# Two layers of cross-attention and FFN: layer 0's maxima turned in f32, weights rounded by Abs and a clamp, two loads and some work reordered

### What is the reference?

```python
# x (16, 256, 256), ctx (16, 256, 192), f32; 16 heads of 16
x = x + xattn0(layernorm(x), ctx, q_w, q_b, kv_w, kv_b, proj_w, proj_b)
x = x + ffn0(layernorm(x), w_gate, w_up, w_down)
x = x + xattn1(layernorm(x), ctx, mask, Wq, Wkv)
x = x + ffn1(layernorm(x), ternary_weight, bias, act_scale)

def xattn0(x, cond, ...):
    q = x @ q_w + q_b;  k, v = split(cond @ kv_w + kv_b)
    attn = softmax(q * 0.25 @ k.T)           # per head
    return (attn @ v) @ proj_w + proj_b

def fp4_quant_dequant(x):                    # blocks of 16
    scale = maximum(max(abs(xb)) / 6, 1e-12)
    xn = xb / scale
    return GRID[searchsorted(MID, abs(xn))] * sign(xn) * scale   # 0, .5, 1, 1.5, 2, 3, 4, 6

def ffn0(x, w_gate, w_up, w_down):           # 256 -> 704 -> 256
    lin = lambda x, w: einsum('bsk,nk->bsn', fp4_quant_dequant(x), fp4_quant_dequant(w))
    return lin(silu(lin(x, w_gate)) * lin(x, w_up), w_down)
```

### What does the change do?

- Layer 0's maxima are no longer split before the turn. TensorE turns the f32 maxima as soon as four pairs are done; ScalarE writes the high f16 part from the bank, VectorE the low part (`max_lo`), and each goes into the stack by a DMA of its own. Layer 1 keeps the split ahead of the turn.
- The rounding numbers of all three weights are now a ScalarE Abs with scale 2^22 into bf16 and a VectorE clamp from below, in place. The exponential, and VectorE's two operations for the down weight, are gone.
- The scaled weights alternate between two buffers, and Pool scales the up weight ahead of gate's grid.
- The up load moves from ScalarE's queue to SyncE's, behind the first sequence's stacks and ahead of the second's; the down load goes ahead of the first maxima's rows.
- VectorE takes the up weight's block maxima and its scale around the second pair of heads, clamps in between, and converts the masks behind the outputs of the first sequence.

```diff
--- before.py
+++ after.py
...
 GROUP = (4, 4)
 
 
-STEP_AT = (1.8, 4.2)
-STEP_EXP = math.log(2.0) / (STEP_AT[1] - STEP_AT[0])
+STEP_LOW = 1.5 * 2.0 ** 22
 LAG = (7, 7)
 PIECES = 4
 
...
 
         wf0 = sb("wf0", [P, IC * C])
         wf1 = sb("wf1", [P, IC * C])
+        wf = (wf0, wf1)
         w_step = sb("w_step", [P, IC * C], BF16)
-        step_bias = sb("step_bias", [P, 1])
 
         xn = sb("xn", [P, I])
         mag = sb("mag", [P, I], BF16)
...
 
         stack = {w: per_batch(f"{w}_stack", [P, NP, N], F16) for w in "qk"}
         v_aug = [per_batch(f"v_aug{l}", [P, T, H, HB]) for l in (0, 1)]
-        negmax = [per_batch(f"negmax{l}", [P, T, 2, NP]) for l in (0, 1)]
-        m_parts = [per_batch(f"m_parts{l}", [P, NP // GROUP[l], T, 2, 2, GROUP[l]], F16) for l in (0, 1)]
-        m_T = [per_batch(f"m_T{l}", [4 * GROUP[l], NP // GROUP[l], N], F16) for l in (0, 1)]
+        negmax = [per_batch(f"negmax{l}", [P, NP // GROUP[l], T, 2, GROUP[l]]) for l in (0, 1)]
+        m_parts = per_batch("m_parts1", [P, NP // GROUP[1], T, 2, 2, GROUP[1]], F16)
+        m_T = per_batch("m_T1", [4 * GROUP[1], NP // GROUP[1], N], F16)
+        m_rows = [per_batch(f"m_rows_{c}", [2 * GROUP[0], NP // GROUP[0], N], F16) for c in ("hi", "lo")]
         probs = sb("probs", [P, 8, T * N])
         oT = sb("oT", [P, 4, N])
         rsum = per_batch("rsum", [P, T, H])
...
                     values(l, (m - 3) // NP, (m - 3) % NP // 2)
 
             def max_t(l, b, f):
-                pe.wait_ge(sem(f"m_parts_ready{l}{b}"), f + 1)
-                transpose16(f"M{l}{b}{f}", [m_parts[l][b][:, f, t].rearrange("p j c h -> p (j c h)")
-                                            for t in range(T)], 4 * GROUP[l])
+                name = f"M{l}{b}{f}"
+                if l == 0:
+                    for h in range(2 * GROUP[0] * f, 2 * GROUP[0] * (f + 1)):
+                        wait_read(pe, f"S0{b}{h}")
+                    take_bank(pe, name)
+                    for t in range(T):
+                        last = nc.tensor.transpose(bank_of(name)[0:2 * GROUP[0], t * P:(t + 1) * P],
+                                                   negmax[0][b][:, f, t].rearrange("p j h -> p (j h)"), ident[:, :])
+                    filled(last, name)
+                    return
+                pe.wait_ge(sem(f"m_parts_ready{b}"), f + 1)
+                transpose16(name, [m_parts[b][:, f, t].rearrange("p j c h -> p (j c h)")
+                                   for t in range(T)], 4 * GROUP[1])
 
             def o_rows(l, b, busy=0):
 
...
                                      parts["q"][1][:, part, j, t * P:(t + 1) * P]).then_inc(sem("q1_stack1"), 16)
 
             def load_max(l, b, f):
+                g = GROUP[l]
+                if l == 0:
+                    sp.wait_ge(sem(f"m_hi{b}"), f + 1)
+                    for c in range(2):
+                        if c == 1:
+                            wait_read(sp, f"M{l}{b}{f}")
+                        rows = slice(SROW + c, SROW + c + HROW + 1, HROW)
+                        sp.dma_start(stack["q"][b][rows, f * g:(f + 1) * g, :], m_rows[c][b][:, f, :]
+                                     ).then_inc(sem(f"m_stack{l}{b}{f}"), 16)
+                    return
                 wait_read(sp, f"M{l}{b}{f}")
-                g = GROUP[l]
                 for j in range(2):
                     row = j * HROW + SROW
                     sp.dma_start(stack["q"][b][row:row + 2, f * g:(f + 1) * g, :],
-                                 m_T[l][b][j * 2 * g:(j + 1) * 2 * g, f, :]).then_inc(sem(f"m_stack{l}{b}{f}"), 16)
+                                 m_T[b][j * 2 * g:(j + 1) * 2 * g, f, :]).then_inc(sem(f"m_stack{l}{b}{f}"), 16)
 
             def store(t, b):
                 wait_read(sp, f"LF{t}{b}")
...
             load("gate", nat["gate"][0:I - whole, IC - 1, :], w_gate[whole:I, :])
             fill_stack("k", 0, 0)
             fill_first_query()
+            load("up", nat["up"][:, 0:IC - 1, :], w_up[0:whole, :].rearrange("(c p) n -> p c n", p=P))
+            load("up", nat["up"][0:I - whole, IC - 1, :], w_up[whole:I, :])
             fill_stack("k", 0, 1)
             fill_stack("q", 0, 1)
-            load_max(0, 0, 0)
             sp.wait_ge(sem("down_padded"), 1)
             load("down", nat["down"][:, :, 0:I], w_down.rearrange("(c p) n -> p c n", p=P))
+            load_max(0, 0, 0)
             load("pj", w_pj[:, :, :], proj_w.rearrange("(c p) n -> p c n", p=P))
             load("q1", w_q1[:, :, :], wq1_t.rearrange("(c p) n -> p c n", p=P))
             load("t", nat_t[:, :, :], wt_t.rearrange("(c p) n -> p c n", p=P))
...
             def weight_abs(n):
 
                 act.wait_ge(sem("w_xn_ready"), (n + 1) * PIECES)
-                nc.scalar.activation(w_step[:, :], wf0[:, :], ACT.Abs).then_inc(sem("w_abs"), 1)
-
-            def weight_exp(n):
-
-                act.wait_ge(sem("step_bias_set"), 1)
-                act.wait_ge(sem("w_abs"), n + 1)
-                nc.scalar.activation(w_step[:, :], w_step[:, :], ACT.Exp, bias=step_bias[:, 0:1], scale=STEP_EXP
-                                     ).then_inc(sem("w_step_ready"), 1)
+                if n > 0:
+                    act.wait_ge(sem("w_grid_ready"), n * PIECES)
+                nc.scalar.activation(w_step[:, :], wf[n % 2][:, :], ACT.Abs, scale=2.0 ** 22
+                                     ).then_inc(sem("w_abs"), 1)
 
             def copy_o(l, b, half):
                 r = round_of(l, b)
...
                                      ).then_inc(sem("o_bank_read"), 1)
 
             def copy_max(l, b, f):
-                copy(f"M{l}{b}{f}", m_T[l][b][:, f, :], bank_of(f"M{l}{b}{f}").bitcast(F16)[0:4 * GROUP[l], 0:N])
+                name = f"M{l}{b}{f}"
+                if l == 0:
+                    wait_filled(act, name)
+                    nc.scalar.activation(m_rows[0][b][:, f, :], bank_of(name)[0:2 * GROUP[0], 0:N], ACT.Copy,
+                                         scale=1.0 / MSC).then_inc(sem(f"m_hi{b}"), 1)
+                else:
+                    copy(name, m_T[b][:, f, :], bank_of(name).bitcast(F16)[0:4 * GROUP[1], 0:N])
 
             def magnitudes(cols):
                 magnitude[0] += 1
...
             parts_hi("q", 0, 1)
             load("kv1", w_kv1[0:CK, :, :], wkv1_t.rearrange("(c p) n -> p c n", p=CK))
             values_in(0, 0)
-            whole = I // P * P
-            load("up", nat["up"][:, 0:IC - 1, :], w_up[0:whole, :].rearrange("(c p) n -> p c n", p=P))
-            load("up", nat["up"][0:I - whole, IC - 1, :], w_up[whole:I, :])
             load("pb", pb[:, :], proj_b.partition_broadcast(P))
+            weight_abs(0)
             values_in(0, 1)
-            weight_abs(0)
-            weight_exp(0)
             values_in(1, 0)
             parts_hi("k", 1, 0)
             parts_hi("k", 1, 1)
             attend(0, 5)
             attend(0, 6)
+            weight_abs(1)
             values_in(1, 1)
-            weight_abs(1)
-            attend(0, 7)
-            weight_exp(1)
-            for n in range(8, 12):
+            for n in range(7, 12):
                 attend(0, n)
             for n, p, k in ((12, 0, 0), (13, 0, 1), (14, 1, 0), (15, 1, 1)):
                 weight_part(0, p, k)
                 attend(0, n)
-            for n in range(16, 20):
+            attend(0, 16)
+            weight_abs(2)
+            for n in range(17, 20):
                 attend(0, n)
             transposed("OX0", 0)
             for n, k in ((20, None), (21, 0), (22, 1)):
...
 
                 src = nat[name][:, :, :].rearrange("p c n -> p (c n)")
                 pool.wait_ge(sem("w_inv_ready"), n + 1)
-                if n > 0:
-
-                    pool.wait_ge(sem("w_grid_ready"), n * PIECES)
+                if n > 1:
+
+                    pool.wait_ge(sem("w_grid_ready"), (n - 1) * PIECES)
                 for i in range(PIECES):
-                    nc.gpsimd.tensor_tensor(b3(piece(wf0, i)), b3(piece(src, i)), rep(blocks(w_inv[n], i)), ALU.mult
-                                            ).then_inc(sem("w_xn_ready"), 1)
+                    nc.gpsimd.tensor_tensor(b3(piece(wf[n % 2], i)), b3(piece(src, i)), rep(blocks(w_inv[n], i)),
+                                            ALU.mult).then_inc(sem("w_xn_ready"), 1)
                 if n == 0:
 
                     pool.wait_ge(sem("w_xn_ready"), PIECES)
...
 
                     pool.wait_ge(sem("w_q_ready"), n * PIECES)
                 for i in range(PIECES):
-                    nc.gpsimd.tensor_tensor(piece(wf0, i), piece(wf0, i), piece(w_step, i), ALU.add
+                    nc.gpsimd.tensor_tensor(piece(wf[n % 2], i), piece(wf[n % 2], i), piece(w_step, i), ALU.add
                                             ).then_inc(sem("w_rounded"), 1)
                 for i in range(PIECES):
                     pool.wait_ge(sem("w_rounded"), n * PIECES + i + 1)
```

(69 more changed lines are left out.)

### What does the profiler show before the change?

How to read it: one execution, slowest core, us unless ns; L and a number is a source line. 1 busy time by engine, 2 the same in 40 slices (tenths; PEclk the granted TensorE clock), 3 DMA queues, 4 the chain that set the end, 5 groups by cost and what they waited for, 6 DMA issues and landing times.

```text
span 176.0 us, 3493 instructions; the slowest of 8 cores (172.3 to 176.0 us)
## 1 busy us (share of the span) xinstructions
PE 144.8 (82%) x1280; PEld 100.2 (57%) x1280; DVE 128.9 (73%) x272; ACT 80.1 (45%) x154; POOL 61.5 (35%) x86
## 2 busy tenths in 40 slices
PE   5789999693879679988988989998999697885512
PEld 5668877471334345865856677787878453342300
DVE  2176598989987935974998877586777759776592
ACT  1124364119679876723632331461012378878300
POOL 8050617878999899600240034004010000001010
PEclk9999999969699999999999999999999969999955
DMA  4975788085000030300000000011001200000011
GB/s 91 221 219 127 149 194 167 4 221 155 2 4 6 2 89 4 77 16 0 0 0 0 0 6 0 0 47 46 0 15 37 45 2 4 2 7 0 2 60 60
DMA packets 14195, 9.14 MB, mean 52 GB/s; under 512 B 3745, under 2 KB 13729, under 8 KB 14178
## 3 DMA queue, kind: packets, MB, share of 16 engines
q1 hardware_dynamic: 11616, 6.63, 15.2%
q10 hardware_dynamic: 2562, 2.30, 5.2%
HBM read 5.18 MB, written 0.52 MB: 32 GB/s over the span
## 4 chain that ended last, share of the span: by engine, by line
PE 43%; issue 21%; DVE 17%; POOL 9%; ACT 4%; DMA 4%; SPq 0%; ACTq 0%; DVEq 0%; POOLq 0%
PE banks L464 9%; PE banks L269 7%; DVE negmax L1171 6%; PE banks L235 5%; PE banks L254 5%; PE banks L291 4%; DMA w_kv<-in_L_xattn_kv_b 3%; ACT probs L786 3%; PE banks L328 3%; PE banks L309 2%; PE banks L263 2%; POOL wf L990 2%; POOL w_grid L994 2%; DVE w_amax L1145 2%; POOL w_quantized L1003 2%
## 5 line engine op out<-in xcount | busy, mean ns | idle before, releaser
L1171 DVE TENSOR_REDUCE negmax<-banks 128x2 f32<-128x512 f32 x64 | 40.4, 683 | 10.5 <-PE banks L291 10.5
L786 ACT ACTIVATE probs<-banks 128x512 f32<-128x512 f32 x64 | 34.0, 601 | 11.6 <-PE banks L309 11.5
L464 PE MATMUL banks<-ident 128*128 128x128 f16 x380 | 28.5, 236 | 2.0 <-POOL ident L1032 2.0
L464 PEld LDWEIGHTS banks<-ident 128*128 128x128 f16 x380 | 25.5, 107 | 6.0 <-issue 3.3
L269 PE MATMUL banks<-w_gu,f_qT 128*128 128x352 f32 x64 | 20.1, 462 | 0.7 <-ACT f_qT L703 0.7
L328 PE MATMUL banks<-probs,v_aug 128*32 128x256 f32 x256 | 18.1, 402 | 2.0 <-ACT oT L819 1.0
L291 PE MATMUL banks<-k_stack,q_stack 48*128 48x256 f16 x128 | 13.0, 285 | 7.2 <-ACT probs L786 3.5
L269 PEld LDWEIGHTS banks<-w_gu,f_qT 128*128 128x128 f32 x64 | 11.8, 190 | 6.8 <-ACT f_qT L703 1.2
L309 PE MATMUL banks<-q_stack,k_stack 50*128 50x256 f16 x128 | 12.7, 287 | 3.3 <-DVE negmax L1171 2.5
L959 POOL TENSOR_TENSOR rstd_L<-var_eps_L,minus_half 128x2 f32<-128x2 f32 x2 | 1.4, 696 | 38.6 <-DVE var_eps_L L1092 38.6
L1015 POOL TENSOR_TENSOR hq<-h_grid,h_scale 128x704 f32<-128x704 f16 x4 | 5.7, 1413 | 25.6 <-DVE h_grid L76 25.6
(11 more groups left out here) (131 smaller groups left out, 235.4 us busy)
## 6 DMA issues: line engine op xcount, KB each, us to landing
k_stack<-k_parts SPq DMA_DIRECT2D x24, 64.0 KB, 2.6
q_stack<-q_parts SPq DMA_DIRECT2D x16, 64.0 KB, 3.4
nat_gate<-in_L_ffn_w_down SPq DMA_DIRECT2D x1, 704.0 KB, 5.9
nat_gate<-in_L_ffn_w_gate SPq DMA_DIRECT2D x1, 640.0 KB, 4.6
nat_up<-in_L_ffn_w_up ACTq DMA_DIRECT2D x1, 640.0 KB, 7.0
xr<-in_x SPq DMA_DIRECT2D x2, 256.0 KB, 7.2
out<-y SPq DMA_DIRECT2D x4, 128.0 KB, 1.8
w_kv<-in_L_xattn_kv_w ACTq DMA_DIRECT2D x2, 192.0 KB, 8.1
```

Of the source, the lines that this page charges most:

```text
L464: nc.tensor.matmul(dst[:, 0:P], ident16[:, :], ident16[:, :], start=True, stop=True)
L786: read(nc.scalar.activation(probs[:, h % 8, :], bank_of(name), ACT.Exp, scale=SCALE), name)
L1171: read(nc.vector.tensor_reduce(negmax[l][b][:, :, j, p], bank_of(name).rearrange("p (t k) -> p t k", t=T), AX_X, ALU.max, negate=True), name)
```

### How long did it take before?

| | |
|---|---|
| Time before, median of 2 | 179.27 us |
| The profiled execution: its own time, its span | 177.81 us, 176.0 us |
| Busy: PE, DVE, ACT, POOL | 82%, 73%, 45%, 35% of the span |
| DVE maxima (L1171), 64 | 40.4 us, 683 ns each |
| ACT exponentials (L786), 64 | 34.0 us, 601 ns each |
| POOL L990 and L994, 12 each | 10.6 us and 10.6 us |
| nat_up load, 640 KB, issue to landing | 7.0 us |
| nat_gate load of w_gate, 640 KB | 4.6 us |

### What did the forecast say?

The prediction took VectorE to set the pace in layer 0's attention, between 23 and 62 us. Its terms, 1.1 - 0.7 + 0.9 + 1.5 = 2.8 us saved, gave 176.5 us, range 174.6 to 178.8.

### Did it help?

Change in run time: +3.4%.

The kernel after takes 185.42 us, the median of 11 runs, against 178.92 us for the kernel before on the same chip: ratio 1.034, 95% interval 1.027 to 1.042. It is slower. (The ratio leaves disturbed runs out, the medians don't, so they don't divide to it exactly.) The profiled execution took 183.87 us and its slowest core, core 6, spans 181.9 us, against 177.81 and 176.0.

What follows compares the result with a forecast made beforehand.

Steps and rivals of the forecast that it cites:

- VectorE saves 1.1 us inside the run of maxima.: Layer 0's attention, VectorE: removing three splits saves 3.7 us, low parts cost 1.2 and clamps 1.4, leaving 1.1 us.
- Less up to 1 us of new idle time while VectorE waits for the up load; 0.7 in the sum.: VectorE's up maximum, moved from 30 to about 24 us, waits for its load: up to 1 us lost, 0.7 summed.
- ScalarE frees 1.5 us of TensorE's 3.5 us wait for exponentials.: Layer 0's attention: ScalarE loses two weight exponentials, 3.1 us, and up's Abs leaves the exponentials' way; 1.5 us gained.
- 0.9 us at the turn of the last maxima.: Between last maximum and its transpose: the fourth split's 1.3 us go, a serial low part gives 0.4 us back.
- The strongest way to slower: VectorE waits 3 us for up, the banks hold TensorE back, 180.5 us.: Up's 704 KB load ahead of the second batch's stacks delays VectorE's maxima; about 180.5 us; slower by over 2%: chance 0.09.
- Everything behind shifts.: After layer 0's attention stage: everything is one chain, so it should all shift with the 2.8 us saved.

### Why was the prediction wrong?

The prediction was 176.5 us, 2.8 us faster than 179.27. The kernel took 185.42 us, 3.4% slower than before by the ratio of the two.

**The main cause** is that the up weight of the FFN is loaded earlier and used earlier. Each of the two makes TensorE wait between 23 and 33 us into the kernel, and TensorE's granted clock then falls to 0.50. Wkv below are the key and value weights of layer 1, the load that TensorE needs next; "the stretch" runs from VectorE's first row maximum to its addition of the first projection, 45.4 to 45.5 us on all cores before the change.

- With the up load alone moved in the kernel before, the time was 187.5 us against 178.1. Up is now issued 1.2 us ahead of Wkv (core 0) instead of 1.7 us behind it (core 4 before). Wkv lands 5.5 to 9.1 us after its issue instead of 4.0 to 5.0, and on the slowest core TensorE waits 3.4 us and runs at half clock for 20 us (clock 0.50 from 25 to 45 us).
- With the loads put back and the new order of the work kept, the time was 186.0 us against 178.1. VectorE takes up's block maxima ahead of the second pair of heads and waits 5.1 to 7.0 us for the load; TensorE waits 4.2 to 6.1 us behind it and falls to half clock on all eight cores.
- With both put back, only the f32 turn, the clamp and the alternating buffers left, it was 178.5 us against 178.8, ratio 0.989.

In the changed kernel, where both are in place, VectorE waits at most 3.2 us for up, but on four cores TensorE waits 2.0 to 3.8 us for Wkv and then runs at half clock for some 16 us; their stretch is 51.9 to 53.6 us. That the earlier load and the earlier use cost the time is shown by these three runs. That it is the clock, and not the waits as such, is shown less well, as said at the end of this part.

That the two loads share their engines is also what the Trainium skill says, page "DMA: Bandwidth & Descriptors", section "Issuing engines are not separate DMA queues": transfers begun on different engines run on the same 16 DMA engines and interleave. By that rule up stands in Wkv's way from another queue too, and the landing times of Wkv, 4.0 to 5.0 us before and 6.1 to 9.3 us after, agree with it.

Step by step:

- *VectorE saves 1.1 us inside the run of maxima.* The low parts, which take the place of the splits, took 0.40 us each, as estimated. The clamp took 0.55 us where Pool was idle or just starting and 1.99 us beside a running Pool, where 0.6 to 0.8 was put. A small error.
- *Less up to 1 us of new idle time while VectorE waits for the up load; 0.7 in the sum.* This is the step that failed, and the one that turned the sign. VectorE's own wait was too small in it: none on one core, 0.35 and 0.51 us on two, and 1.2 to 3.2 us on the other five. Above all it was taken to be the whole price of the moved load. Wkv was not in the sum: TensorE waited 2.0 to 3.8 us for it on the four slow cores, and the half clock behind the wait was not priced either. Their stretch grew by 6.4 to 8.1 us.
- *ScalarE frees 1.5 us of TensorE's 3.5 us wait for exponentials.* The wait, 3.3 to 5.0 us over the eight cores before, fell by more, to 0.5 us on the four slow cores and to nothing on the others, but on those others another took its place, so this step failed too. The Abs of up now waits for Pool to finish gate's grid in the buffer that both share: ScalarE idles 5.84 us ahead of it on core 4, VectorE 4.16 us, TensorE 5.39 us. With a second buffer six cores of eight had a stretch of 42.3 to 44.9 us, where the changed kernel's best four have 47.4 to 49.0, but the two with a late Wkv kept the time at 185.2 us. In the run with turn and clamp alone, where the exponentials of the weights are gone too, TensorE still waited 3.1 us for exponentials on every core, and the stretch was no shorter than before.
- *0.9 us at the turn of the last maxima.* None. TensorE turns the last maxima earlier, but ScalarE does the down weight's Abs (1.52 us) ahead of the high part, and VectorE idles 3.10 us for it; TensorE's waits of 1.4 and 0.4 us for the last split and its rows became 0.7 for ScalarE's copy and 1.4 for the low rows. The rows, core 6: ScalarE, then VectorE, then TensorE.

```profile
63.71 1.52 ACT L826 ACTIVATE w_step<-wf 128x1536 bf16<-128x1536 f32 x1
65.08 0.36 ACT L843 ACTIVATE m_rows_hi<-banks 8x256 f16<-8x256 f32 x1
```

```profile
65.47 0.41 DVE L1208 SCALAR_TENSOR_TENSOR m_rows_lo<-banks,m_rows_hi 8x256 f16<-8x256 f32 x1 [3.10 <-ACT m_rows_hi L843]
```

```profile
67.81 0.39 PE L308 MATMUL banks<-q_stack,k_stack 50*128 50x256 f16 x4 [1.42 <-DMA q_stack<-m_rows_lo]
```

- *The strongest way to slower: VectorE waits 3 us for up, the banks hold TensorE back, 180.5 us.* The right load, and on core 2 the right wait, 3.2 us, but on the slow cores TensorE waits for Wkv; the way that was named is the one that the run with the loads put back shows. The price was too low. (By the prediction's own sum 3 us in place of 0.7 give 178.8; what the rest of 180.5 is, it does not say.) The stretch grew by 2.1 to 3.3 times TensorE's wait: on core 6 Wkv cost 2.0 us of wait and 3 x 1.8 = 5.4 us of slow products, 7.4 in all, and the stretch grew by 6.6 (52.1 against 45.5).
- *Everything behind shifts.* Nearly: on the slowest cores the stretch grew by 6.6 us and what follows by 0.9 (109.75 against 108.9), while the first maximum came 1.6 us sooner; 5.9 us, the difference of the spans. The kernel's time is that of its slowest core, and four of eight with the half clock are enough to set it.

Still open is how much of the loss is the clock's. With TensorE kept busy by dummy products through the wait for Wkv, the early half clock went on seven cores of eight (stretch 47.5 to 51.1 us), and the time stayed at 186.1 us. On those seven the wait on the shared buffer came back, up to 5.4 us, and half clock came behind it: on core 1 some 10 us of it between 39 and 55 us, where the kernel before has some 7 on that core (estimates from mean clocks of 0.68 and 0.79). What follows the stretch took 109.0 to 112.1 us. So the half clock moved there more than it went, and no run shows the new order on all eight cores with neither of the two. The length of a wait alone does not tell whether the clock falls: a wait of 1.1 us for VectorE was followed by the half clock on one core and not on another of the same run, and with both loads moved in the kernel before, a core without any wait for Wkv had 7 us of half clock behind a 1.3 us wait for VectorE, where the unchanged kernel has the same wait on all cores and 3 us of half clock behind it on two.

### What carries over to other kernels?

Before a load is moved ahead, look for the next load that a busy engine needs, and for its slack: Wkv had landed 1.3 us before TensorE began on it (issued at 16.42, 4.2 us to landing, used at 21.95 on core 4), and behind the moved load it took 2.2 us longer on the same core (6.4 against 4.2). Price a wait of TensorE in a stage of f32 products with the half clock that may follow it, not one for one, and take the worst core: the waits for Wkv ran from 0.5 to 3.8 us in one execution. When an engine's order is changed, follow each shared buffer as well as each operand: VectorE's wait of 3.2 to 4.2 us ahead of up's clamp, on four cores, was on none with a second buffer.

### What did the runs show of the hardware?

A TensorE that waits can lose half of its clock and not get it back while it works. Core 6 of the changed kernel, granted clock and busy time by stretch (the first numbers are the length and TensorE's busy time, the third from the end the clock):

```profile
27.00:43.00 16.00, 16.00 (x63) 10.12 (x62) 10.09 (x17) 4.24 (x6) 15.01 (x18) 0.50 0.34 99
43.00:50.00 7.00, 4.46 (x54) 2.48 (x54) 6.08 (x9) 3.33 (x8) 5.59 (x7) 0.94 0.19 35
50.00:57.00 7.00, 6.98 (x58) 2.70 (x50) 4.44 (x9) 4.67 (x9) 4.91 (x7) 0.55 0.00 1
```

Busy for 16.00 of 16.00 us, mostly with f32 products, it stayed at 0.50; it rose at about 44 us, behind f16 dummy products, and fell again behind a wait of 1.91 us that ended at 49.5 us. The Trainium skill, page "TensorE: Matmul & The Clock Gate", section "Part 1: The HAM clock gate (the "warmup" mystery)", says that the throttled clock is the default and activity releases it. The fall behind a wait agrees; that 16 us of work did not release it here does not, and the measurement decides.

A VectorE operation between bf16 buffers, 128x1536, took 0.54 us at 61 us in core 4, with Pool idle, and 1.99 us at 38 us, beside Pool's products: 3.7 times as long for the same work.
